# Four one-bank accumulators, half-size units and one-matmul maxima beside attention, with output biases by matmul and 1 MB weight casts

## What was changed

1. AUX becomes four accumulators of one bank each, and a unit takes the free one whose last user is oldest.
2. K, Q, Q2, B, O, P and T units are cut in two halves of 512 columns of output (V, G and D keep their work and lay their two results of 256 columns side by side in one bank). All but S1, T, N and M are dealt in parts of two matmuls (G, D and V: four) a slot; before, an item was up to sixteen.
3. An S1 unit is one head (one matmul and a mask) where it was two, and its VectorE reduction one of up to 512 elements a row where it was one of up to 1024. M units, too, are one head each, with four buffers for them.
4. The experts' down biases: before, GpSimd multiplied and added them for each expert and half (32 instructions). Now four N units on TensorE (8 coefficients by 512 columns) and four VectorE additions.
5. GpSimd's casting loads of 2 MB and 4 MB are issued in parts of 1 MB (the weights of Wk, Wq, Wv apart by five slots; at the start with waits between them).
6. The rotated queries of blocks 0 to 3 go straight from ST to QP and no longer through DRAM. A V unit's two ScalarE copies are one, and the output rows' additions and statistics work by halves.

```diff
-    PARTS = {"K": 2, "Q": 2, "Q2": 1, "V": 1, "B": 2, "O": 2, "P": 2, "G": 1, "D": 1, "T": 1, "S1": 1, "M": 1}
+    PARTS = {"K": 4, "Q": 4, "Q2": 2, "V": 4, "B": 4, "O": 4, "P": 4, "G": 4, "D": 4, "T": 1, "N": 1, "S1": 1, "M": 1}
+    LIGHT = ("S1", "T", "N", "M")
...
-        return [Unit("S1", s, p, qt, c) for p in range(2) for qt in range(4) for c in range(j + 1)]
+        return [Unit("S1", s, h, qt, c) for h in range(4) for qt in range(4) for c in range(j + 1)]
...
-                        items.append((share, 1 if x.kind == "T" else 4, (x, p, parts)))
-                        if p < parts - 1 and short and short[0][0] < share + (0.15 if s > 3 else 0.0):
-                            items.append((share, 1, (short.pop(0)[1], 0, 1)))
+                        items.append((share, 1, (x, p, parts)))
...
-            for kind in (True, False) if s > 3 else (None,):
-                mine = [y for y in items if kind is None or (y[2][0].kind in ("S1", "T")) == kind]
+            for kind in (True, False):
+                mine = [y for y in items if kind is None or (y[2][0].kind in Unit.LIGHT) == kind]
...
+                    if s < 4 and kind:
+                        k = int(share * n)
...
-        held, last, flip = [None, None], [None, None], 0
+        held, last = [None] * 4, [None] * 4
...
-                    x.bank = 1 - flip if held[1 - flip] is None else flip
-                    assert held[x.bank] is None
-                    x.slot0, x.prev, flip = k, last[x.bank], x.bank
+                    free = [b for b in range(4) if held[b] is None]
+                    x.bank = min(free, key=lambda b: (last[b].u if last[b] is not None else -1, b))
+                    x.slot0, x.prev = k, last[x.bank]
...
+def halves(kind, a=0, b=None):
+    return [Unit(kind, a, i) if b is None else Unit(kind, a, b, i) for i in range(2)]
...
-    AUX = [es.enter_context(nc.psum_tensor(f"AUX{i}", [128, 1024], F32)) for i in range(2)]
+    AUX = [es.enter_context(nc.psum_tensor(f"AUX{i}", [128, 512], F32)) for i in range(4)]
...
-        for hh in range(2):
-            h = 2 * p + hh
-            i = e.matmul(aux[:, 512 * hh:512 * hh + cols],
-                         qp[:, qbuf(s), h, 128 * qt:128 * (qt + 1)], kp[:, n % NSLOT, h, 0:cols],
-                         start=True, stop=not masked)
+        i = e.matmul(aux[:, 0:cols], qp[:, qbuf(s), h, 128 * qt:128 * (qt + 1)], kp[:, n % NSLOT, h, 0:cols],
+                     start=True, stop=not masked)
...
+        if x.kind == "N":
+            e.wait_ge(s_ct, 5)
+            e.wait_ge(s_dnb, 16)
+            e.matmul(aux[:, :], SG[0:8, 128 * x.a:128 * (x.a + 1)],
+                     XN[2][0:8, 512 * x.b:512 * (x.b + 1)], start=True, stop=True).then_inc(s_u, 1)
...
-        e.tensor_reduce(mx[:, m, 2 * p:2 * p + 2, qt, c],
-                        aux[:, :].rearrange("p (b n) -> p b n", b=2)[:, :, 0:cols],
-                        axis=AX.X, op=ALU.max).then_inc(s_mx, 1)
+        e.tensor_reduce(mx[:, m, h, qt, c:c + 1], AUX[x.bank][:, 0:s1_cols(x)], axis=AX.X, op=ALU.max).then_inc(s_mx, 1)
...
-            for half in range(2):
-                e.activation(EOS[x.rope % 2][:, nq * half:nq * (half + 1)], aux[:, 512 * half:512 * half + nq], AF.Identity,
-                             bias=BKQ[:, col + half:col + half + 1]).then_inc(s_eo, 1)
+            e.activation(EOS[x.rope % 2][:, nq * x.b:nq * (x.b + 1)], aux[:, 0:nq], AF.Identity,
+                         bias=BKQ[:, col + x.b:col + x.b + 1]).then_inc(s_eo, 1)
...
-    def pool_dnb(e, ex, u):
...
-        e.tensor_scalar(XN[2][:, :], row[:, :], COEF[:, 16 + 8 * u + ex:17 + 8 * u + ex], None,
-                        ALU.mult).then_inc(s_dt, 1)
-        e.wait_ge(s_dt, 2 * ex + u + 1)
-        e.tensor_tensor(a, XN[2][:, :], a, ALU.add).then_inc(s_dm, 1)
...
-        e.dma_start(X0[0], io["x0T"][0]).then_inc(s_xs[0], 16)
+        half_x0(0, 0)
+        half_x0(0, 1)
...
+        elif x.kind == "Q2":
...
+                    e.dma_start(qp[0:64, b, 2 * pr + hh, 0:256],
+                                st[64 * hh:64 * (hh + 1), 256 * pr:256 * (pr + 1)]).then_inc(s_qp[b], 16)
```

More of the change, by code:

```diff
@@ L121, in block @@
             for b in range(0, n, length):
-                where = [i for i in range(n) if any(x.kind not in ("S1", "T") for x, _, _ in at[i])]
+                where = [i for i in range(n) if any(x.kind not in Unit.LIGHT for x, _, _ in at[i])]
                 if lo:
@@ L129, in block @@
                     continue
-                many = [y for y in at[i] if y[0].kind not in ("S1", "T")]
+                many = [y for y in at[i] if y[0].kind not in Unit.LIGHT]
                 y = many[-1] if i < b else many[0]
@@ L175, in build @@
                     short += even(self.s1_chunk(4, 7 - (n - 18)), f, f + 0.25)
-                longs += [(0.9, Unit("B"))]
+                longs += [(0.9, x) for x in halves("B")]
                 short += even(self.s1_chunk(4, 3), 0.85, 1.0)
@@ L183, in build @@
         alone(self.proj(24))
-        alone(self.s1_chunk(4, 0) + [Unit("M", 4, 0), Unit("M", 4, 1)])
+        alone(self.s1_chunk(4, 0) + [Unit("M", 4, h) for h in range(4)])
         pieces = [Unit("G", e, i) if i < 8 else Unit("D", e, i - 8) for e in range(NE) for i in range(12)]
@@ L203, in build @@
             if m == 0:
-                longs += [(0.25, Unit("O", 3, 0)), (0.3, Unit("O", 3, 1)), (0.6, Unit("T", 0)), (0.62, Unit("T", 1))]
+                longs += [(0.25, x) for x in halves("O", 3, 0)] + [(0.3, x) for x in halves("O", 3, 1)]
+                short += even([x for u in range(2) for x in halves("T", u)], 0.6, 0.64)
+                short += even([x for u in range(2) for x in halves("N", u)], 0.7, 0.74)
             else:
@@ L219, in build @@
         for qt in range(4):
-            self.slots.append((None, [(Unit("O", 35, qt), 0, 1)]))
-            self.slots.append((None, []))
+            for x in halves("O", 35, qt):
+                self.slots.append((None, [(x, 0, 1)]))
         for _ in range(6):
@@ L255, in number @@
                     if x.kind in ("K", "Q", "Q2"):
-                        x.rope, ropes = ropes, ropes + 1
+                        x.rope, ropes = ropes, ropes + x.b
         self.slot_of = {t: k for k, (t, _) in enumerate(self.slots) if t is not None}
-        self.ropes = [x for x in self.units if x.rope >= 0]
+        self.ropes = [x for x in self.units if x.rope >= 0 and x.b == 1]
         self.maxdone = {}
@@ L295, in qbuf, with q_loads @@
     return 3 if s >= 4 and (s - 4) % 8 == 0 else s % 3
[L298 to L302, removed]
+def q_loads(s):
+    return sum((4 + (x == 3)) if x < 4 else 1 for x in range(s + 1) if qbuf(x) == qbuf(s))
 def mbuf(s):
@@ L437, in build_program @@
     s_hb, s_h1t = sem("h1_bf"), sem("h1_t")
-    s_dnb = [sem(f"dnb{i}") for i in range(2)]
+    s_dnb, s_rt, s_ct = sem("down_bias_ld"), sem("routing_t"), sem("coef_t")
     s_of = sem("of_st")
@@ L517, in pe_maxima @@
         masked = c >= 2 * qt if s < 4 else c == qchunk(s)
-        for hh in range(2):
-            h = 2 * p + hh
-            i = e.matmul(aux[:, 512 * hh:512 * hh + cols],
-                         qp[:, qbuf(s), h, 128 * qt:128 * (qt + 1)], kp[:, n % NSLOT, h, 0:cols],
-                         start=True, stop=not masked)
[L523 to L528, removed]
+        i = e.matmul(aux[:, 0:cols], qp[:, qbuf(s), h, 128 * qt:128 * (qt + 1)], kp[:, n % NSLOT, h, 0:cols],
+                     start=True, stop=not masked)
+        if masked and s < 4:
+            i = e.matmul(aux[:, :], IDENT[:, :], MASKS[:, 512 * (c - 2 * qt):512 * (c - 2 * qt + 1)],
+                         start=False, stop=True)
+        elif masked:
+            i = e.matmul(aux[:, cols - 128:cols], IDENT[:, :], MASKD[:, :], start=False, stop=True)
         i.then_inc(s_u, 1)
     def pe_turn(e, x):
-        s, p = x.a, x.b
-        e.wait_ge(s_m, od.max_count[(s, p)])
+        s, h = x.a, x.b
+        e.wait_ge(s_m, od.max_count[(s, h)])
         e.wait_ge(s_zero, 1)
[L535 to L538, removed]
+        for qt in range(2 if s < 4 else 4):
+            i = e.matmul(AUX[x.bank][0:65, 128 * qt:128 * (qt + 1)],
+                         mz[:, od.max_count[(s, h)] % 4, qt, :], IDENT[:, :], start=True, stop=True)
         i.then_inc(s_u, 1)
@@ L597, in pe_unit @@
             e.wait_ge(s_hb, x.a + 1)
-            for k in range(8):
-                i = e.matmul(aux[:, 128 * k:128 * (k + 1)], H1[:, 1024 * x.a + 128 * k:1024 * x.a + 128 * (k + 1)],
-                             IDENT[:, :], start=True, stop=True)
+            for k in range(4):
+                h0 = 1024 * x.a + 512 * x.b + 128 * k
+                i = e.matmul(aux[:, 128 * k:128 * (k + 1)], H1[:, h0:h0 + 128], IDENT[:, :], start=True, stop=True)
             i.then_inc(s_u, 1)
+            return
+        if x.kind == "N":
[3 more added lines that the diff above has]
```

(151 more changed lines are left out.)

247 lines of the change are left out of this document (123 added, 124 removed).

## The computation

```python
x = L0_attn_x                                   # (8, 4096, 1024), f32
x = layernorm(x + attention(x))                 # 16 heads of 64, causal, rope over the full width
x = layernorm(x + ffn(x))

# attention:
Q, K, V = x @ Wq + bq, x @ Wk + bk, x @ Wv + bv
Q, K = rope(Q, K)                               # even/odd pairs; angles over 512 frequencies
attn = softmax(where(causal, -inf, Q @ K.T) / sqrt(64))
out = (attn @ V) @ Wo + bo

# ffn: 8 experts, top 2, clamped swiglu
gate_up = x[sorted] @ gate_up_proj[e] + gate_up_bias[e]
down = (swiglu(gate_up) @ down_proj[e] + down_bias[e]) * weight[token, e]
out = zeros.at[token].add(down)
```

## Where the time went without the edit

| | |
|---|---|
| median, lowest, highest of 3 runs | 3019.81, 3018.91, 3138.1 us |
| the profiled execution, its own time | 3028.39 us |
| span of the profiled core (2, the slowest) | 3026.9 us |
| spans of the 8 cores | 3000.9 to 3026.9 us, granted clock 0.964 to 0.974 |
| PE busy | 2449.4 us (81%), 14135 matmuls |
| DVE busy | 1781.4 us (59%), 2004 instructions |
| ACT busy | 1744.2 us (58%), 3551 instructions |
| POOL busy | 894.0 us (30%), 635 instructions |
| DMA | 225.82 MB, mean 75 GB/s |

### Its profile

The page is one execution under the profiler, slowest core; times in us unless marked ns, Lnnn a source line. Parts: engine busy times, 40 slices in busy tenths (PEclk is TensorE's granted clock), DMA queues, the critical chain, the costliest instruction groups (busy, mean ns, idle before and its releaser), DMA issues.

```text
span 3026.9 us, 50385 instructions; the slowest of 8 cores (3000.9 to 3026.9 us)
## 1 busy us (share of the span) xinstructions
PE 2449.4 (81%) x14135; PEld 1252.4 (41%) x14400; DVE 1781.4 (59%) x2004; ACT 1744.2 (58%) x3551; POOL 894.0 (30%) x635
## 2 busy tenths in 40 slices
PE   3887777758888888988988889888887677788876
PEld 1554433324444454444444444444444333333332
DVE  3331354646666566766766666566554777877833
ACT  1343324646666666766666666666666456666666
POOL 1444644394223243132222341322322111000101
PEclk8998989989999999999999999999999899999998
DMA  8346644322232243322323333233322222111122
GB/s 150 87 84 134 160 107 110 64 67 52 62 64 62 62 101 73 76 37 57 70 57 72 83 70 67 39 64 66 62 51 64 65 84 77 65 67 60 37 79 77
DMA packets 99788, 225.82 MB, mean 75 GB/s; under 512 B 12068, under 2 KB 62020, under 8 KB 93636
## 3 DMA queue, kind: packets, MB, share of 16 engines
q0 software_dynamic: 19440, 80.22, 16.9%
q1 hardware_dynamic: 80084, 142.34, 15.0%
HBM read 246.24 MB, written 44.06 MB: 96 GB/s over the span
## 4 chain that ended last, share of the span: by engine, by line
PE 56%; DVE 17%; issue 9%; ACT 6%; DMA 5%; POOL 4%; SPq 1%; DVEq 0%; ACTq 0%; another core or an unknown queue 0%; POOLq 0%
DVE MX L757 12%; PE AUX L520 11%; PE CTX L706 10%; PE S L680 10%; PE AUX L613 8%; PE AUX L618 4%; PE AUX L635 4%; PE AUX L640 3%; ACT P L1052 3%; DMA TAB<-tab 2%; PE AUX L646 2%; POOL XN L1188 1%; ACT EO L1001 1%; DMA q_d<-ST 1%; PE AUX L537 1%
## 5 line engine op out<-in xcount | busy, mean ns | idle before, releaser
L757 DVE TENSOR_REDUCE MX<-AUX 128x2 bf16<-128x1024 f32 (+3 forms) x1200 | 1346.6, 1142 | 796.1 <-PE AUX L520 522.1
L1052 ACT ACTIVATE P<-S 128x512 bf16<-128x512 f32 (+3 forms) x2304 | 1172.8, 562 | 426.6 <-PE S L680 261.1
L520 PE MATMUL AUX<-KP,QP 128*128 128x512 bf16 (+3 forms) x2319 | 682.3, 365 | 291.7 <-DVE MX L757 120.1
L706 PE MATMUL CTX<-P,VP 128*128 128x512 bf16 (+3 forms) x2224 | 807.3, 364 | 122.7 <-ACT P L1052 82.3
L680 PE MATMUL S<-QP,KP 128*128 128x512 bf16 (+3 forms) x2250 | 810.5, 365 | 9.5 <-ACT P L1052 2.9
L520 PEld LDWEIGHTS AUX<-KP,QP 128*128 128x128 bf16 x2400 | 210.1, 98 | 589.6 <-issue 459.3
L706 PEld LDWEIGHTS CTX<-P,VP 128*128 128x128 bf16 x2304 | 225.5, 98 | 451.1 <-issue 285.6
L804 POOL TENSOR_TENSOR ST<-EO,TAB 128x1024 bf16<-128x1024 bf16 x76 | 161.0, 2119 | 726.0 <-ACT EO L1001 682.1
L680 PEld LDWEIGHTS S<-QP,KP 128*128 128x128 bf16 x2304 | 226.1, 98 | 162.8 <-issue 6.8
L1001 ACT ACTIVATE EO<-AUX,CF 128x512 bf16<-128x512 f32 (+1 forms) x168 | 104.5, 673 | 245.0 <-PE AUX L613 230.7
L613 PE MATMUL AUX<-XT,WK 128*128 128x512 bf16 x618 | 160.6, 404 | 29.6 <-DMA XT<-x0T 23.3
(11 more groups left out here) (126 smaller groups left out, 2340.4 us busy)
## 6 DMA issues: line engine op xcount, KB each, us to landing
FW<-gu POOLq DMA_DIRECT2D x64, 512.0 KB, 6.2
XT<-xbf_d SPq DMA_DIRECT2D x24, 1024.0 KB, 6.2
TAB<-tab SPq DMA_DIRECT2D x48, 384.0 KB, 6.7
FW<-dn POOLq DMA_DIRECT2D x32, 512.0 KB, 6.2
KP<-ST SPq DMA_DIRECT2D x192, 64.0 KB, 3.3
XN<-x SPq DMA_DIRECT2D x20, 512.0 KB, 5.2
out<-XN SPq DMA_DIRECT2D x20, 512.0 KB, 2.9
QP<-q_d SPq DMA_DIRECT2D x32, 260.0 KB
```

Of the source, the lines that this page charges most:

```text
L520: i = e.matmul(aux[:, 512 * hh:512 * hh + cols], qp[:, qbuf(s), h, 128 * qt:128 * (qt + 1)], kp[:, n % NSLOT, h, 0:cols], start=True, stop ...
L706: e.matmul(CTX[:, c0:nq], vp[:, n % NSLOT, kt % 4, VO[h]:VO[h] + 128], P[t % 3][:, c0:nq], start=first, stop=last).then_inc(s_pv, 1)
L757: e.tensor_reduce(mx[:, m, 2 * p:2 * p + 2, qt, c], aux[:, :].rearrange("p (b n) -> p b n", b=2)[:, :, 0:cols], axis=AX.X, op=ALU.max).the ...
L1052: e.activation(P[t % 3][:, c0:nq], S2[sbank(t)][:, c0:nq], AF.Exp, scale=0.125).then_inc(s_exp, 1)
```

## Timing with the edit

The kernel now needs 10.3% less time.

| | before | after |
|---|---|---|
| time, runs compared | 3018.91 to 3021.07 us | 2706.02 and 2709.56 us |
| ratio, 95% interval | | 0.8966 [0.894, 0.8992] |
| span of the profiled core | 3026.9 us (core 2) | 2708.0 us (core 3) |
| PE, DVE, ACT, POOL busy | 2449.4, 1781.4, 1744.2, 894.0 us | 2409.4, 1896.7, 1791.2, 824.4 us |
| DVE, ACT instructions | 2004, 3551 | 3332, 3529 |

The kernel takes 10.3% less time. (The plain median of the four runs after is 2796.95 us, because in two of them one die ran at a lower clock; such runs and dies are left out of every comparison here.)

The account below looks back on a forecast made before the run. TensorE was taken to set the pace, with no engine full and the lost time waiting from slot to slot. 3020 - 170 - 28 - 20 + 25 = 2827, about 2825 us, 8 times in 10 between 2745 and 2935.

Parts of the forecast that it names:

- No engine is full and the loss is waiting from slot to slot; most of it for an accumulator: The 32 blocks: TensorE sets the pace, working 521.6 of 600 us in the middle; most lost time is waiting for accumulators.
- Accumulator waits of 280 us, of which 170 go: TensorE's matmuls: all accumulator waits about 280 us; with four one-bank accumulators, units wait four back, saving some 170 us.
- Waiting is all that is saved: Whole kernel: the savings summed were waits, the queries' way through DRAM and the start's loads; no saving in TensorE's busy time.
- The context's wait for exp: Context matmuls in the blocks: their wait for exp, 82.3 us, is left alone by the change.
- The down-bias chain costs 28 us: GpSimd's down-bias chain, running until 682.8 us: the single 28.0 us wait for FT behind it goes whole.
- 20 us from loads and direct queries: The queries' way through DRAM and the start's loads: may give another 20 us.
- VectorE pays 180 us more, 25 of it exposed: Maxima reductions: two of 512 take 1.38 us against 1.23, 180 us more; 25 charged in early maxima and late short blocks.
- The strongest way to the other side: Accumulator waits: if VectorE's queue causes them, they return for maxima and exp, about 3090 us; slower by over 2%, chance 0.05.

## Afterwards

### Why the prediction had the direction right and the size too small

The prediction was 2825 us, 8 times in 10 between 2745 and 2935; the changed kernel took 2706 and 2710.

The main cause of the 10.3%: with four one-bank PSUM accumulators, a projection or expert piece can hold one while the maxima's matmuls take turns on the others, so TensorE, which takes its instructions in order, seldom stands still with scores and context behind it until VectorE or ScalarE has read an accumulator. On core 0, whose matmuls are all on record, the time that TensorE waited for an accumulator fell from 339.8 to 74.7 us, 265 of the 312 us that the core gained (24 of the 265 are a single wait behind GpSimd's chain for the down biases). Cutting the changed kernel back to three accumulators gave 2857 us, to two 3703 us. The even dealing of two matmuls a slot is a second term and needs the first: taking it away from the changed kernel cost about 75 us, and giving it to the old kernel with its two accumulators cost some 230 us.

Point by point:

- *No engine is full and the loss is waiting from slot to slot; most of it for an accumulator.* Right: on core 0 the waits for accumulators were 339.8 of 537.0 us of idle time. From 1100 to 1700 us of the run TensorE was busy for 522 us before and for 578 after, at a granted clock of 1.00 both times, 2.4 GHz.
- *Accumulator waits of 280 us, of which 170 go.* This is the step that failed. The sum had been made from the largest rows of the waits; all of them together, less the one long wait behind the bias chain, are about 316 us on core 0 (339.8 - 23.9). And not 6 in 10 of them went but three quarters: 241 us (265 - 24). Most of these waits are simply absent, 144 after the change where there were 408, and those that are left are shorter, 0.52 us on average where they were 0.78 without the long one. This alone does not bring the forecast to 2706: the next step and the one on exp were left out of the sum.
- *Waiting is all that is saved.* An omission: on core 0 TensorE's busy time fell too, with almost the same matmuls (14400 and 14408) and the same granted clock over the run (0.972 and 0.971). Its busy time over the whole run, first before, then after, stands in the first number behind the two lengths:

```profile
0.00:9999.00 9999.00, 2456.57 (x14400) 1249.29 (x14400) 1777.34 (x2004) 1743.92 (x3551) 894.84 (x635) 0.99 0.10 23
```

```profile
0.00:9999.00 9999.00, 2407.84 (x14408) 1277.96 (x14408) 1894.36 (x3332) 1791.32 (x3529) 824.31 (x621) 0.99 0.09 22
```

  The timeline of the changed kernel on core 0 shows why:

```profile
1200.18 0.38 PE L726 MATMUL CTX<-P,VP 128*128 128x512 bf16 x1
...
1200.40 0.38 PE L700 MATMUL S<-QP,KP 128*128 128x512 bf16 x1
...
1200.61 0.38 PE L532 MATMUL AUX<-KP,QP 128*128 128x512 bf16 x1
...
1200.83 0.38 PE L726 MATMUL CTX<-P,VP 128*128 128x512 bf16 x1
```

  A matmul of 512 columns lasts 0.38 us, but in an unbroken stream the next begins 0.215 us after it. The last one before a wait shows its whole length, some 0.165 us as busy time in which nothing else starts. There are 614 - 295 = 319 waits fewer; 49 us over them is 0.153 us each. An estimate from the two traces bears this out: counted over all waits, with 0.2155 us as a 512-column matmul's share of the stream and narrower ones in proportion, the tails are some 101 us before and 50 us after.

  The Trainium skill's page "TensorE: Matmul & The Clock Gate" gives the length in "Single matmul latency": (398 + 512) / 2.4 = 379 ns. The trace agrees. For the spacing, its section "Back-to-back issue gap" gives 512/2.4 + 2.5 = 216 ns as the isolated gap, and about 131 ns for a stream with weight loads. The stream here has a weight load for each matmul, and its 0.215 us agree with the 216 ns and not with the 131.
- *The context's wait for exp (a context matmul needs the tile that ScalarE has put through exp) is left alone.* Wrong: it fell from 83.7 to 55.8 us on core 0. With the four accumulators but whole units in one slot it was 104.1 us, so the dealing is what shortens it. Against that the context's wait until VectorE has copied the context before it rose from 36.4 to 53.9 us, a cost that the prediction did not have. The added reductions on VectorE do not explain it by themselves: with the same reductions and whole units it was 33.9 us. It comes with the even dealing; by what way is not shown.
- *The down-bias chain costs 28 us.* Right in kind and nearly in size: the old kernel with that chain cut to 8 of 1024 columns was 21 us faster (12 to 31).
- *20 us from loads and direct queries.* Not tested apart. The start is 15 us shorter, but the waits for DMA as a whole rose, 66.2 to 78.5 us on core 0; among them is the wait for the keys' store (KP from ST), 15.6 us before and 27.6 after on the profiled cores. The maxima's wait for queries that come through DRAM fell from 18.5 to 9.6 us on core 0, and the wait for the keys rose there by about as much, 14.7 to 24.8. Which of the load edits did which is open.
- *VectorE pays 180 us more, 25 of it exposed.* The reductions took 114 us more (1346.6 to 1460.7 busy us), not 180: a reduction of 512 lasts 688 ns by its own record, as estimated, but 2016 of them are busy for 1323.7 us together, 657 ns each, so in a row each begins before the last has quite ended:

```profile
L779 DVE TENSOR_REDUCE MX<-AUX 128x1 bf16<-128x512 f32 x2016 | 1323.7, 688 | 395.5 <-PE AUX L532 274.0 <-PE AUX L535 82.6 <-PE AUX L538 27.2
```

  How much of it is exposed was not measured. The last eight blocks, where VectorE is busiest (248 of 300 us between 2300 and 2600), gained 5%, and the second eight of the 32 gained 12%; the two groups differ in other work too.
- *The strongest way to the other side, that VectorE's queue and not the number of accumulators is what is waited for.* It did not come. VectorE went from 59 to 70% busy and the waits went all the same; with two accumulators instead of four and the same reductions they came back, to 778.5 us.

Core 0's account in TensorE's time is: accumulators -241, bias chain -24, the tails of matmuls ahead of waits -49, exp -28, the context's copy +18, DMA +12, in sum -312 us, which is what its span fell. The prediction's was -170, -28, -20 for loads and queries and +25 for VectorE, -193 us. The miss of 119 us is 71 us of accumulator waits, 49 us of tails and 28 us of exp's wait that were not counted, against 32 us on the loads' side (20 forecast, and 12 the other way); the bias chain gave 4 us less than forecast, and the copy cost 18 us where 25 had been charged for VectorE.

What the runs leave open is how the 209 us split that remain between the old kernel and the changed one with whole units (core 0: 3008.7 - 2774.8, less 25 us for the bias chain). In them are the number of accumulators, one-head maxima (whose reduction frees an accumulator after 0.69 us and not 1.23), half units, loads and direct queries. Halving the units without raising the number is no gain: the changed kernel with two one-bank accumulators and whole units took 3201 us.

A unit has to wait for its bank's reader because the result in it is still unread. The Trainium skill's page "PSUM — Partial Sum Buffer", section "PSUM bank collisions raise a hardware error", gives a further reason to guard with semaphores, by bank and quadrant or simply by bank: when a matmul and a reader meet in one bank, the chip does not stall either of them but raises an error. No run here shows a collision; what the runs show is the price of the guard.

### What to carry to other kernels

Where one in-order engine writes PSUM for several readers, count the accumulators that stay free while the longest unit holds one: with one free here the kernel took 3703 us, with two 2857, with three 2708. Look at that count before you spread a long unit over slots: with two accumulators in all the spreading cost 230 us in the old kernel and 502 in the changed one, with four it brought 75; with three it was not tried both ways. And price a wait of TensorE at its idle time plus the tail of the matmul before it, about 0.15 us here, and sum all rows of the waits, not the largest.

### What the runs showed of the hardware that was not expected

- TensorE's busy time is not its work: for the same 14408 matmuls it was 2407.8 us with 295 waits (four accumulators), 2586.0 us with 958 (two, whole units) and 2745.3 us with 1460 (two, spread units). The last two are 0.27 and 0.29 us for each further wait, more than a tail of 0.165 us: the granted clock was lower there too (0.968 and 0.952, against 0.971), and pauses too short to be counted as waits may be in it.
- VectorE's reductions out of PSUM overlap a little in a row: 657 ns each in sum, 688 ns by their own records.
- With two accumulators, one of them held by an expert piece, the maxima's loop through the other turned round in 1.33 us, for 0.22 us of matmul stream and 0.69 us of reduction; the rest, about 0.42 us, is the matmul's tail (0.165) and the two hand-overs (0.11 and 0.15).
